# A graph network on one core: the order of the node-pair chain in the third pass, and two of eight target batches compared on the chip

## The chip, the cores and the metric

One Trainium2 chip, one of its cores, one launch. The metric is the device time of the whole program in microseconds (us). Five engines work side by side, each in its own program order, and meet at semaphores: TensorE (PE, its weight loads listed as PEld), VectorE (DVE), ScalarE (ACT), GpSimd (POOL) and SyncE (SP). Transfers are issued by SP, ACT and POOL; all of them are carried by the core's 16 DMA engines.

## The reference

Four graph layers with residual sums on 12,500 nodes of 32 features and 212,500 edges, each behind a layer norm and a relu. Cut to what matters here:

```python
h = relu(layernorm(x)); x = x + rgcn(h, src, dst, edge_type_16, edge_weight1)         # pass 0
h = relu(layernorm(x)); x = x + cheb(h, edge_index, edge_weight, W, b)                # passes 1 and 2
h = relu(layernorm(x)); x = x + relational_attention(h, src, dst, edge_type_86, ...)  # pass 3
h = relu(layernorm(x)); x = x + mean_of_neighbours(h, src, dst)                       # pass 4

def cheb(x, ...):                       # w_hat from edge_weight and the degrees
    Tx1 = prop(x); Tx2 = 2 * prop(Tx1) - x          # prop: sum over edges of w_hat * v[src] into dst
    return relu(x @ W[0] + Tx1 @ W[1] + Tx2 @ W[2] + b)
```

The third pass is the second `prop`. While it runs, nodes whose sums are whole are already finished: the layer's output, the next layer norm, and the table of messages (86 relations per node) from which the attention pass gathers.

## The kernel before, in words

Edges are sorted by target. Half of them are handled in blocks without a gather: 26 blocks in the third pass. A block's edges lie in 49 buckets by source; a one-hot matrix of the sources (128 x 128 per bucket and half, made by VectorE from numbers that SP spreads over the partitions) picks the source rows on TensorE, and a one-hot matrix of the targets (128 x 256 per bucket) adds them to the block's sums, again on TensorE. The 49 buckets go in eight **batches** (7, then seven times 6), and one batch is one **step** `q` of 0 to 7 in the loops named `pick_weighed`; four steps are a **half block** here. The other half of the edges go by GpSimd's indirect gathers, four groups for each block, at steps 0, 2, 4 and 6 (`HIDDEN`).

In the second pass VectorE makes the target one-hots (`compare_targets`, L1902) and SP stores them to DRAM (`targets_d`). In the third pass SP brings all eight batches of each block back (`return_targets`, L709) into two buffers in turn (`TO_RING`).

What one step of the third pass does, by engine:

- **VectorE** (L1923 on): compares the sources of batch q+1 (L1892, two instructions), scales the picked rows of batch q by the edge weights (L1948), subtracts high and middle parts that ScalarE has rounded (L1957, L1962), and at odd steps adds a gathered group's sums (L1666), weighs the next group (L1640) and compares its targets (L2117). At step 2 it adds the block's sums (L1912).
- **ScalarE** (L960 on): rounds the high part of batch q (L973) and the middle part of batch q-1 (L977), lays out row numbers (L907) at odd steps, and then does one of four **pieces** of a node pair.
- **TensorE** (L1329 on): one piece of a pair, the picks of batch q+3 (L1305), a gathered group at even steps (L1194), and the sums of batch q (`send`, L1325).

A **pair** is two tiles of 128 nodes; there are 49. When its sums are whole it goes through a chain that is laid by hand into the steps, at most one pair for each half block:

- VectorE ends it (L2073, step 2 or 6), ScalarE copies its sums out (`stage_pair`, L1090, same step).
- TensorE multiplies them by the weights (`sum_pair`, L1407), inside the pick that stands in its own step 3 or 7, right behind a piece. Since picks run three batches ahead, that pick is batch 6 or the next block's 2, and it waits for L1948 of batch 4 or 0.
- VectorE takes the products (`take_sums`, L2083) in step 6 or 2, ahead of that step's L1948, and at the end of that step makes the residual sum, mean and variance (`vary_pair`, L2089 to L2101). ScalarE takes the root (L1095, step 6 or 2); VectorE scales (`norm_pair`, L2107 to L2113, end of step 7 or 3).
- TensorE transposes (L1414, behind the pick in its step 6 or 2), ScalarE copies that (L1100, step 0 or 4), TensorE makes the attention's target side (L1423, L1424), ScalarE copies it (L1110).
- Pieces 0 to 3 follow in ScalarE's steps 0 to 3 or 4 to 7: two copies of the node rows (L1115, which wait until the stores of the piece two before have landed), four copies of TensorE's products (L1119), and two stores to the table, issued by ScalarE itself (L1124). TensorE makes the products of piece h (L1428, L1432) one step earlier by its own count; it waits for ScalarE's copies of piece h-1 (`s_copied`).

Behind the last block, ScalarE's and TensorE's loops go on until the pairs that are under way are done; then the last pair follows, and the attention pass starts when all stores have landed.

Of the kernel before, what the change touches and what calls it, by code (L numbers as in the profile page):

```python
# [60 lines left out]
TO_RING = {1: 2, 2: 2, 4: 4}  # L61
COMPARED = (3, 7)
RETURNED = (0, 1)
# [54 lines left out]
def gnn_kernel(nc, x, src, dst, et16, et86, ew, ew1, w0, comp0, w1, b1, w2, comp2, selfw,  # L118
# [14 lines left out]
    with ctx:  # L133
# [457 lines left out]
        def _(sp):  # L591
# [138 lines left out]
            def spread_and_return(h, ahead, soon, returned):  # L730

                s = (1, 2, 4)[h]
                n = UNIT[s] * NBATCH

                def spread(i, f, m):
                    spread_low(h, i, (f + m // n) * UNIT[s] + m % n // NBATCH, m % NBATCH)

                def give_back(i, f, m):
                    if m % n // NBATCH in returned and (s == 2 or m % NBATCH not in COMPARED):
                        return_targets(h, i, (f + m // n) * UNIT[s] + m % n // NBATCH, m % NBATCH)  # L740

                def turn(i, f, last):
                    for m in range(n):
                        if m + ahead < n or not last:
                            spread(i, f, m + ahead)
                        if m + soon < n or not last:
                            give_back(i, f, m + soon)

                for m in range(ahead):
                    spread(0, 0, m)  # L750
                for m in range(soon):
                    give_back(0, 0, m)
                with sp.Fori(0, TURNS[s] - 1) as i:
                    turn(i, 0, False)
                turn(0, TURNS[s] - 1, True)
# [94 lines left out]
        def _(act):  # L850
# [100 lines left out]
            def pick_and_lay_out(s, h):  # L951
# [8 lines left out]
                def pick_weighed(i, f, first, last):  # L960
# [4 lines left out]
                    for q in range(NBATCH + (9 if last else 0)):  # L965
# [18 lines left out]
                        if q - 1 in HIDDEN[s]:  # L984
                            lay_out_next(s, i, HIDDEN[s][q - 1], f)
                        if s == 2:
                            if q % 4 == 0 and not first:
                                next_part(act, rooted, turned, turn_pair)
                            if not first and q < NBATCH:
                                next_piece(act, q % 4, turned, built, build_piece)  # L990
                            if q in (NBATCH, NBATCH + 4):
                                next_pieces(act, range(4), turned, built, build_piece)
                            if q % 4 == 2 and not first:
                                next_part(act, made, rooted, root_pair)
                            if q % 4 == 2 and (q >= 6 or not first) and q < NBATCH + 4:
                                next_pair(act, i * TURN + (f + q // NBATCH) * TURN, made, stage_pair)
# [193 lines left out]
        def _(pe):  # L1190
# [94 lines left out]
            def pick_and_sum(s, h):  # L1285
# [43 lines left out]
                def pick_weighed(i, f, first, last):  # L1329
                    if first:  # L1330
                        for q in range(3):
                            pick(i, f, q)
                    for q in range(NBATCH):
                        if s == 1:
                            t = 4 * i + (4 * f + q // 2)
                            own_products(t) if q % 2 else turn_own(t)
                        if s == 2 and not first:
                            next_piece(pe, (q - 3) % 4, turned, built, build_piece)
                        sums = s == 2 and q % 4 == 3 and (q >= 7 or not first)
                        if q + 3 < NBATCH or not last:  # L1340
                            pick(i, f, q + 3, sums)
                        elif sums:
                            next_pair(pe, i * TURN + f * TURN, made, sum_pair)
                        if s == 2 and q % 4 == 2 and not first:
                            next_part(pe, made, turned, turn_pair)
                        if q in HIDDEN[s]:
                            multiply_group(s, i, HIDDEN[s][q], f)
                        send(i, f, q)
                    if s == 2 and last:
                        next_pieces(pe, range(1, 4), turned, built, build_piece)  # L1350
                        next_part(pe, made, turned, turn_pair)
                        next_pair(pe, i * TURN + (f + 1) * TURN, made, sum_pair)
                        next_pieces(pe, range(4), turned, built, build_piece)
                        next_part(pe, made, turned, turn_pair)
# [233 lines left out]
        def _(dve):  # L1588
# [287 lines left out]
            def pick_and_sum(s, h):  # L1876
# [4 lines left out]
                if s == 2:  # L1881
                    made, taken, varied, normed = [dve.alloc_register(f"dve_{n}") for n in ("made", "taken", "varied", "normed")]
                    for r in (made, taken, varied, normed):
                        dve.reg_mov(r, 0)
# [10 lines left out]
                def compare_targets(i, e, q):  # L1895
# [5 lines left out]
                    for k in range(n):  # L1901
                        op = V.tensor_scalar(to_oh[s][q % TO_RING[s]][:, k, :], iota2[:, :], at_f[:, e % UNIT[s], b0 + k:b0 + k + 1], None, ALU.is_equal)  # L1902
                    return op.then_inc(s_made, 1) if s == 1 else op.then_inc(s_there[q % 4], 16)

# [18 lines left out]
                def pick_weighed(i, f, first, last):  # L1923

                    def goes(q):
                        return (q >= 0 or not first) and (q < NBATCH or not last)

                    if first:
                        if s == 1:
                            start_block(i, f)  # L1930
                            dve.drain()
                        compare_sources(i, f, 0)
                    for q in range(NBATCH + ((8 if s == 2 else 4) if last else 0)):
                        if goes(q + 1):
                            compare_sources(i, f, q + 1)
                        if q < NBATCH:
                            dve.wait_ge(s_got, count(i, f, q, 3))
                        if s == 2 and q % 4 == 2 and not first:
                            next_part(dve, made, taken, take_sums)
                        if q < NBATCH:  # L1940
# [7 lines left out]
                            V.tensor_tensor(rows, of, by.unsqueeze(2).to_broadcast([P, n, D]), ALU.mult).then_inc(s_wgh, 1)  # L1948
                        if s == 1 and goes(q - 1):
                            compare_targets(i, f, q - 1)  # L1950
                        dve.drain()
                        if s == 1 and q == 0 and not first:
                            start_block(i, f)
# [28 lines left out]
                        if s == 2 and q % 4 == 2 and (q >= 6 or not first) and q < NBATCH + 4:  # L1982
                            next_pair(dve, i * TURN + (f + q // NBATCH) * TURN, made, end_pair)
                        if s == 2 and q % 4 == 2 and not first:
                            next_part(dve, taken, varied, vary_pair)
                        if s == 2 and q % 4 == 3 and not first:
                            next_part(dve, varied, normed, norm_pair)

                def pick_turn(i, f, first, last):
                    for e in range(UNIT[s]):  # L1990
# [5 lines left out]
                        for q in range(NBATCH):  # L1996
                            if q + 1 < NBATCH or e + 1 < UNIT[s] or not last:
                                compare_sources(i, n, q + 1)
                            if q == 4 and (e + 1 < UNIT[s] or not last):
                                start_block(i, n + 1)  # L2000
                            if e not in RETURNED or q in COMPARED:
                                compare_targets(i, n, q)
# [476 lines left out]
```

## Time and profile before

| what | value |
|---|---|
| time before, median of 3 runs | 7553.54 us (7550.62 to 7555.81) |
| the profiled execution's own time | 7557.19 us |
| its span | 7555.4 us |
| busy: PE, PEld, DVE, ACT, POOL | 64%, 54%, 59%, 32%, 69% of the span |
| mean granted TensorE clock | 0.644 of full speed |
| third pass, without its first start-up | about 3490 to 4757 us of the span |
| DMA over the span | 778.01 MB, mean 103 GB/s |

Busy time leaves out waits, register work and the issuing of transfers, so an engine with a low share can still be the one that sets the pace. The trace is one execution; its times are counted from the span's start.

### The profile page before, as it was taken

Reading aid. Unit: us, or ns where it says so; the run is one execution under the profiler, and the core shown is the slowest. Engines: PE = TensorE matmul, PEld = TensorE weight load, DVE = VectorE, ACT = ScalarE, POOL = GpSimd, SP = SyncE. Lnnn points to the kernel's source line nnn. Section 1 sums busy time; section 2 is a strip of 40 time slices with the busy share of each in tenths; the row PEclk is TensorE's granted clock in tenths of the full one; section 3 lists DMA queues with packets and bytes.
Section 4 is the critical chain, followed back from the end, with each engine's and each line's share of the span. In section 5 each row is a group of like instructions: output and inputs, shape, how many; then the busy total and the mean of one; then the engine's idle time right before and its main releaser. Section 6 shows DMA issues by size and latency. Waiting matters only on the chain. (4 is left out here: it accounts for less than half of the span.)

```text
span 7555.4 us, 149897 instructions
## 1 busy us (share of the span) xinstructions
PE 4797.7 (64%) x41375; PEld 4089.9 (54%) x41376; DVE 4473.8 (59%) x13819; ACT 2380.2 (32%) x7420; POOL 5213.8 (69%) x5417
## 2 busy tenths in 40 slices
PE   5333333333335677777777776777777777777888
PEld 2222222222224555556666665677777777776777
DVE  5555555557778888885555554444444444446876
ACT  4444444440002222222555555211111111113332
POOL 2777777777765777774766663677777777775774
PEclk6555555555556666666887887555555555557998
DMA  7000000000003444444898988222222222224775
GB/s 175 14 14 14 14 14 14 14 14 13 13 12 98 128 127 126 127 127 118 288 304 293 307 291 271 60 41 41 41 41 41 41 41 41 41 41 123 218 216 167
DMA packets 547178, 778.01 MB, mean 103 GB/s; under 512 B 226905, under 2 KB 383097, under 8 KB 546997
## 3 DMA queue, kind: packets, MB, share of 16 engines
q1 hardware_dynamic: 317381, 416.33, 18.1%
q0 software_dynamic: 173168, 146.14, 11.8%
q10 hardware_dynamic: 56448, 213.62, 7.2%
q8 instruction: 53, 0.87, 0.0%
q14 instruction: 128, 1.05, 0.0%
HBM read 445.42 MB, written 330.21 MB: 103 GB/s over the span
## 5 line engine op out<-in xcount | busy, mean ns | idle before, releaser
L793 POOL DMA_INDIRECT arena<-table,ibuf x3328 | 3151.2, 947 | 1237.4 <-issue 1123.1
L793 POOL DMA_INDIRECT arena<-nodes,ibuf x2080 | 2059.9, 990 | 967.6 <-issue 635.0
L1194 PE MATMUL ps_agg<-mem_a,arena 128*32 128x80 f32 (+1 forms) x3744 | 472.7, 308 | 566.7 <-DVEq L1647 511.8
L1194 PE MATMUL ps_agg<-mem_b,arena 128*32 128x80 f32 (+1 forms) x3744 | 457.4, 301 | 505.7 <-DVEq L1647 492.2
L1194 PEld LDWEIGHTS ps_agg<-mem_a,arena 128*32 128x32 f32 (+1 forms) x3744 | 414.9, 156 | 626.4 <-DVEq L1647 529.7
L1194 PEld LDWEIGHTS ps_agg<-mem_b,arena 128*32 128x32 f32 (+1 forms) x3744 | 400.5, 152 | 555.6 <-DVEq L1647 515.4
L1463 PE MATMUL ps_agg<-tbuf,msg 128*64 128x80 f32 x2496 | 373.6, 344 | 330.7 <-DVE msg L2140 330.7
L1065 ACT ACTIVATE att<-score 128x8 f32<-128x8 f32 x208 | 43.3, 208 | 1649.0 <-DVE score L2131 1649.0
L1463 PEld LDWEIGHTS ps_agg<-tbuf,msg 128*64 128x64 f32 x2496 | 336.0, 226 | 351.8 <-DVE msg L2140 351.8
L916 ACT ACTIVATE tbuf<-O,tbuf 128x49 bf16<-128x49 bf16 x1664 | 448.5, 363 | 76.7 <-DVE H L1814 76.7
L1892 DVE TENSOR_SCALAR tbuf<-idx_a,pcol 128x768 bf16<-128x768 bf16 (+1 forms) x1040 | 402.7, 429 | 93.8 <-issue 44.9
L1666 DVE TENSOR_TENSOR big<-big,ps_agg 32x80 f32 (+1 forms) x468 | 108.4, 232 | 541.9 <-PE ps_agg L1194 476.6
L2123 DVE TENSOR_TENSOR msg<-arena,ps_z 128x256 f32<-128x256 f32 x208 | 87.7, 422 | 551.6 <-DMA arena<-table,ibuf 551.6
L1640 DVE TENSOR_TENSOR arena<-arena,ew_s 128x256 f32<-128x256 f32 x416 | 177.0, 425 | 360.0 <-DMA arena<-table,ibuf 295.7
L1458 PE MATMUL ps_wide<-yw,mem_b 80*128 80x33 f32 x1680 | 380.6, 403 | 1.2 <-ACT yw L1047 1.2
L1458 PE MATMUL ps_h<-yw,mem_b 80*128 80x33 f32 x1664 | 377.0, 403 | 0.0
L1458 PEld LDWEIGHTS ps_wide<-yw,mem_b 80*128 80x128 f32 x1680 | 366.3, 331 | 19.1 <-issue 17.8
L1458 PEld LDWEIGHTS ps_h<-yw,mem_b 80*128 80x128 f32 x1664 | 362.8, 331 | 17.8 <-issue 17.8
L907 ACT COPY ibuf<-idx_a 128x8 int32 x208 | 39.7, 196 | 933.0 <-DMA arena<-table,ibuf 930.9
L1216 PE MATMUL ps_wide<-O,not_before 128*128 128x392 bf16 x156 | 82.3, 528 | 358.3 <-DVE H L1814 358.3
L1450 PE MATMUL ps_wide<-ident,tbuf 128*80 128x128 f32 x1248 | 297.7, 421 | 0.0
L2174 DVE TENSOR_TENSOR big<-big,ps_agg 64x80 f32 x208 | 47.8, 230 | 401.3 <-PE ps_agg L1463 401.3
(417 smaller groups left out, 11941.6 us busy)
## 6 DMA issues: line engine op xcount, KB each, us to landing
table<-tbuf ACTq DMA_DIRECT2D x294, 544.5 KB
idx_a<-lows_d SPq DMA_DIRECT2D x637, 192.0 KB
targets_d<-tbuf SPq DMA_DIRECT2D x182, 384.0 KB, 2.4
H<-targets_d SPq DMA_DIRECT2D x182, 384.0 KB
arena<-table,ibuf POOLq DMA_INDIRECT x3328, 2.4
O<-targets_d SPq DMA_DIRECT2D x130, 384.0 KB
table<-tbuf ACTq DMA_DIRECT2D x98, 495.0 KB
arena<-nodes,ibuf POOLq DMA_INDIRECT x2080
```

The costliest lines, as they stand in the source:

```text
L793: nc.gpsimd.indirect_dma_start(out=INTO[s][:, k, c, 0:WIDTH[s]], out_offset=None, in_=TABLE[s], in_offset=bass.IndirectOffsetOnAxis(ap=ibu ...
L916: op = nc.scalar.mul(moved[:, j, 2 + part, :], by_bucket[:, j, :], of)
L1194: last = nc.tensor.matmul(ps_agg[ROW0[s]:ROW0[s] + CHN[s], 0:WIN], narrow[:, k, c, 0:CHN[s]], onehots[b][:, c, :], start=(c == 0), stop=(c ...
L1216: nc.tensor.matmul(ps_wide[:, r, 0:392], not_before[:, :], bucket_oh[:, at], start=True, stop=False)
L1450: nc.tensor.transpose(ps_wide[0:WIN, c // 4, (c % 4) * P:(c % 4 + 1) * P], rows[:, c, :], ident[:, :])
L1458: last = nc.tensor.matmul(y_own[b][:, c, :], onehot_t[:, c, :], yw[:, :], start=True, stop=True)
L1463: last = nc.tensor.matmul(ps_agg[0:2 * D, 0:WIN], msg[:, c, :], onehots3[k][:, c, :], start=(c == 0), stop=(c == CH - 1))
L1640: V.tensor_tensor(rows, rows, by[:, of].unsqueeze(2).to_broadcast([P, CH, D]), ALU.mult)
L1666: V.tensor_tensor(into, into, ps_agg[r0:r1, 0:WIN], ALU.add)
L1892: op = V.tensor_scalar(from_oh[s][q % 2][:, a, 0:n * CAP], lows[q % RING][:, 0:n * CAP], pcol2[:, a:a + 1], None, ALU.is_equal)
L2123: V.tensor_tensor(msg[:, :, D:2 * D], gbuf[:, k, :, PAIR:PAIR + D], last_in_ps.unsqueeze(2).to_broadcast([P, CH, D]), ALU.mult)
L2174: V.tensor_tensor(into, into, ps_agg[0:2 * D, 0:WIN], ALU.add)
```

## The change

Three edits, all in the third pass (`s == 2`):

- Batches 3 and 7 of each block are compared by VectorE (six `tensor_scalar` of 128 x 256 each, issued at the next step between L1948 and the drain) and no longer brought back by SP. The third pass therefore copies the block's slot numbers to `at_f` at each block's start as well.
- Taking and varying are one part (`take_and_vary`), which VectorE runs at the end of steps 0 and 4. Scaling moves to the end of steps 1 and 5.
- TensorE's transpose moves to its steps 0 and 4, its pieces by two steps; ScalarE's copy of the transpose moves to steps 2 and 6, its root to steps 0 and 4, its pieces by two steps. Ending, staging and the sums stay where they are.

The constant, and `give_back` of SP:

```diff
-COMPARED = (3, 7)
+COMPARED = {1: range(NBATCH), 2: (3, 7), 4: (3, 7)}
...
                 def give_back(i, f, m):
-                    if m % n // NBATCH in returned and (s == 2 or m % NBATCH not in COMPARED):
+                    if m % n // NBATCH in returned and m % NBATCH not in COMPARED[s]:
```

`pick_weighed` of ScalarE:

```diff
                         if s == 2:
+                            if q % 4 == 2 and not first:
+                                next_part(act, rooted, turned, turn_pair)
+                            if not first and q < NBATCH + 2:
+                                next_piece(act, (q - 2) % 4, turned, built, build_piece)
+                            if q == NBATCH + 3:
+                                next_pieces(act, range(4), turned, built, build_piece)
                             if q % 4 == 0 and not first:
-                                next_part(act, rooted, turned, turn_pair)
-                            if not first and q < NBATCH:
-                                next_piece(act, q % 4, turned, built, build_piece)
-                            if q in (NBATCH, NBATCH + 4):
-                                next_pieces(act, range(4), turned, built, build_piece)
-                            if q % 4 == 2 and not first:
                                 next_part(act, made, rooted, root_pair)
                             if q % 4 == 2 and (q >= 6 or not first) and q < NBATCH + 4:
                                 next_pair(act, i * TURN + (f + q // NBATCH) * TURN, made, stage_pair)
```

`pick_weighed` of TensorE:

```diff
                         if s == 2 and not first:
-                            next_piece(pe, (q - 3) % 4, turned, built, build_piece)
+                            next_piece(pe, (q - 1) % 4, turned, built, build_piece)
                         sums = s == 2 and q % 4 == 3 and (q >= 7 or not first)
...
-                        if s == 2 and q % 4 == 2 and not first:
+                        if s == 2 and q % 4 == 0 and not first:
                             next_part(pe, made, turned, turn_pair)
...
                     if s == 2 and last:
-                        next_pieces(pe, range(1, 4), turned, built, build_piece)
+                        next_piece(pe, 3, turned, built, build_piece)
```

`pick_weighed` of VectorE (in `pick_turn` and `compare_targets` only the new form of the table and of a semaphore's index stands):

```diff
                     if first:
-                        if s == 1:
-                            start_block(i, f)
-                            dve.drain()
+                        start_block(i, f)
+                        dve.drain()
...
-                        if s == 2 and q % 4 == 2 and not first:
-                            next_part(dve, made, taken, take_sums)
...
-                        if s == 1 and goes(q - 1):
+                        if (q - 1) % NBATCH in COMPARED[s] and goes(q - 1):
                             compare_targets(i, f, q - 1)
                         dve.drain()
-                        if s == 1 and q == 0 and not first:
+                        if q == 0 and not first:
                             start_block(i, f)
...
-                        if s == 2 and q % 4 == 2 and not first:
-                            next_part(dve, taken, varied, vary_pair)
-                        if s == 2 and q % 4 == 3 and not first:
+                        if s == 2 and q % 4 == 0 and not first:
+                            next_part(dve, made, varied, take_and_vary)
+                        if s == 2 and q % 4 == 1 and not first:
                             next_part(dve, varied, normed, norm_pair)
+
+                def take_and_vary(t):
+                    take_sums(t)
+                    vary_pair(t)
```

## Rows read from the trace of the kernel before

**Rows 1.** Stretches, the third pass's loop: us, busy us by engine, clock, DMA share, GB/s.
```profile
3700.00:4640.00 940.00, 730.09 (x11304) 629.10 (x11303) 528.22 (x1607) 513.62 (x1555) 637.56 (x657) 0.83 0.91 299
```

**Rows 2.** Waits of the third pass: total us, times, longest us.
```profile
ACT big L1110 <- PE ps_h L1424: 89.9, 49, 4.8
ACT tbuf L1115 <- DMA table<-tbuf: 77.0, 53, 3.8
```

**Rows 3.** ScalarE in order of time, one half block: start us, us.
```profile
4132.81 0.35 ACT L973 CAST mem_a<-msg 128x192 bf16<-128x192 f32 x1 [1.30 <-issue]
...
4135.26 0.53 ACT L1110 COPY big<-ps_h 33x128 f32 x2 [1.69 <-PE ps_h L1424]
...
4139.47 0.35 ACT L973 CAST mem_b<-msg 128x192 bf16<-128x192 f32 x1 [1.22 <-DVE msg L1948]
...
4141.94 0.45 ACT L1119 COPY tbuf<-ps_z 128x330 f32<-128x330 f32 x1
...
4146.24 0.88 ACT L1115 COPY tbuf<-O 128x352 f32 x2 [1.93 <-DMA table<-tbuf]
...
4149.85 0.20 ACT L1095 ACTIVATE tdev<-tdev 128x2 f32<-128x2 f32 x1 [1.29 <-issue]
...
4151.85 0.34 ACT L973 CAST more_rows<-msg 128x192 bf16<-128x192 f32 x1
```

**Rows 4.** ScalarE, nine half blocks later, the same operation.
```profile
4339.16 0.38 ACT L973 CAST mem_a<-msg 128x224 bf16<-128x224 f32 x1 [1.71 <-issue]
```

**Rows 5.** TensorE in order of time, the half block of rows 3.
```profile
4133.97 0.63 PE L1423 MATMUL ps_h<-ht,a2a 128*97 128x128 f32 x2
...
4135.76 0.63 PE L1407 MATMUL ps_wide<-w,sums_t 128*128 128x32 f32 x4
...
4138.40 0.60 PE L1428 MATMUL ps_wide<-w2f,ht 32*128 32x396 f32 x2 [0.43 <-ACT tbuf L1119]
...
4139.14 0.32 PE L1432 MATMUL ps_wide<-rel_const,ones 1*128 1x12 f32 x4
...
4153.70 2.33 PE L1194 MATMUL ps_agg<-mem_b,arena 128*32 128x80 f32 x16
...
4157.27 0.69 PE L1423 MATMUL ps_h<-ht,a2a 128*97 128x128 f32 x2
```

**Rows 6.** TensorE, a gathered group and the sums behind it, earlier.
```profile
4095.07 1.29 PE L1194 MATMUL ps_agg<-mem_a,arena 128*32 128x80 f32 x16 [1.25 <-issue]
4096.29 0.86 PE L1325 MATMUL ps_agg<-H,mem_a 128*96 128x256 bf16 x6
```

**Rows 7.** VectorE in order of time, the half block of rows 3.
```profile
4131.22 0.35 DVE L1948 TENSOR_TENSOR msg<-ps_wide,slot_ew 128x192 f32<-128x192 f32 x1
...
4144.16 0.17 DVE L2101 TENSOR_SCALAR tdev<-tdev 128x2 f32<-128x2 f32 x1
...
4148.14 0.83 DVE L2117 TENSOR_TENSOR mem_a<-iota,drel 128x640 f32<-128x640 f32 x1 [0.23 <-issue]
4150.09 0.17 DVE L2107 RECIPROCAL tdev<-tdev 128x2 f32<-128x2 f32 x1 [1.11 <-ACT tdev L1095]
...
4151.34 0.75 DVE L1892 TENSOR_SCALAR H<-idx_a,pcol 128x768 bf16<-128x768 bf16 x2 [0.48 <-issue]
```

**Rows 8.** TensorE, the last pair's sums, in the tail.
```profile
4715.82 1.06 PE L1407 MATMUL ps_wide<-w,sums_t 128*128 128x32 f32 x4 [3.51 <-ACT sums_t L1090]
```

**Rows 9.** VectorE, taking and varying that pair.
```profile
4717.14 0.22 DVE L2083 SCALAR_TENSOR_TENSOR tsq<-ps_wide,dinv 128x64 f32<-128x64 f32 x1 [14.38 <-PE ps_wide L1407]
...
4719.40 0.17 DVE L2101 TENSOR_SCALAR tdev<-tdev 128x2 f32<-128x2 f32 x1
```

**Rows 10.** ScalarE groups of the third pass's loop: busy us, mean ns, idle before.
```profile
L1100 ACT COPY ht<-ps_h 128x128 f32<-128x128 f32 x46 | 11.9, 258 | 0.8 <-PE ps_h L1414 0.8
```

**Rows 11.** VectorE in the fifth pass: one batch of six target comparisons.
```profile
7030.55 1.25 DVE L1902 TENSOR_SCALAR O<-iota,at_f 128x256 bf16<-128x256 bf16 x6
```

**Rows 12.** DMA issues of 3700 to 4640 us: count, size of each.
```profile
H<-targets_d SPq DMA_DIRECT2D x145, 384.0 KB
```

More of the change, by code:

```diff
@@ L1881, in pick_and_sum @@
                 if s == 2:
-                    made, taken, varied, normed = [dve.alloc_register(f"dve_{n}") for n in ("made", "taken", "varied", "normed")]
-                    for r in (made, taken, varied, normed):
+                    made, varied, normed = [dve.alloc_register(f"dve_{n}") for n in ("made", "varied", "normed")]
+                    for r in (made, varied, normed):
                         dve.reg_mov(r, 0)
@@ L1902, in compare_targets @@
                         op = V.tensor_scalar(to_oh[s][q % TO_RING[s]][:, k, :], iota2[:, :], at_f[:, e % UNIT[s], b0 + k:b0 + k + 1], None, ALU.is_equal)
-                    return op.then_inc(s_made, 1) if s == 1 else op.then_inc(s_there[q % 4], 16)
+                    return op.then_inc(s_made, 1) if s == 1 else op.then_inc(s_there[q % TO_RING[s]], 16)
                 def add_block(i, e):
@@ L2000, in pick_turn @@
                                 start_block(i, n + 1)
-                            if e not in RETURNED or q in COMPARED:
+                            if e not in RETURNED or q in COMPARED[s]:
                                 compare_targets(i, n, q)
```

## The prediction

> **What bounds the kernel now.** The page's slices show the stretch in which the edit lies: from 3700 to 4640 us every engine is busy and the DMA engines nearly full. The stretches view gives it in numbers [rows 1]: TensorE 78% busy at 0.83 of its clock, GpSimd 68%, VectorE 56%, ScalarE 55%, DMA 0.91. Busy time names no bound here, so the waits come next [rows 2], and of ScalarE there are only two that matter over the pass: 89.9 us for the attention side's products, which it has itself asked for a moment before, and 77.0 us for stores that have not landed. Then ScalarE in order of time. The same operation stands at 4132.81 and, nine half blocks later, at 4339.16 [rows 3, 4]: 206.35 / 9 = 22.93 us for a half block. In the one that rows 3 show, the reader is to see that ScalarE waits for the products (1.69 us, ahead of L1110) and for stores (1.93 us, ahead of L1115), and that what lies between the other rows is its own program: copies, register work, and the issuing of two stores behind each piece, which the busy share leaves out. So ScalarE in program order sets the pace, at about 21.0 us without the store wait; the DMA engines follow closely.
>
> VectorE and TensorE have room. The sums of a pair (L1407) are released by L1948 of batch 4 or 0, which ended at 4131.57 [rows 7]; they ran from 4135.76 to 4136.39 [rows 5], because a piece and what is ahead of it stood before them on TensorE. VectorE needs them two steps later, and nobody waited.
>
> **The change part by part.**
>
> *Loads.* Batches 3 and 7 hold 12 of 49 buckets. The 145 loads of 384 KB [rows 12] and one of 448 KB beside each seven are about 66.5 MB in 940 us, of 299 GB/s x 940 us = 281 MB [rows 1], so 24%; a quarter of that is 5.8% of the DMA work, and the share falls from 0.91 to 0.86. The transfers themselves are on no chain of waits. What they can give is ScalarE's wait for stores: at least nothing, at most the 77.0 us [rows 2]. The reorder helps it too: staging stays in steps 2 and 6, where piece 0 now is, so 1.8 us (L1095 to L973, 2.00 us less the root's 0.20) [rows 3] come between the stores of piece 0 and piece 2, whose wait was 1.93. I take this wait as gone.
>
> *Compares.* A batch of six took 1.25 us [rows 11]; two make 2.5 us for a block. The copy into `at_f` has no row in this stretch: between nothing and the 0.35 us of a small ScalarE cast [rows 3], under 10 us in 26 blocks; I take nothing. Both lie in steps 0 and 4, ahead of the new take, and are hidden by its wait (next part). Without that cover they cost 26 x 2.5 = 65 us.
>
> *One part for two.* One conditional part less on VectorE in each half block, in the same cover: nothing, at most 0.5 us of it (22 us in all) if VectorE were the bound.
>
> *The chain two steps sooner.* `sum_pair` stays where it was on TensorE, behind a piece and inside the pick that waits for L1948 of step 4 (or 0). But VectorE now wants it at the end of that same step, in program order. Behind the waiting take stand its variance, all of step 5, and the source compare of step 6, for which TensorE's pick waits, behind which its transpose now stands. I follow one round from the end of the sums to the end of the next:
>
> - sums to the first operation of take: 4715.82 + 1.06 to 4717.14 [rows 8, 9], 0.26
> - take and vary: 4717.14 to 4719.57 [rows 9], 2.43
> - step 5 up to the end of L2117: 4144.33 to 4148.97 [rows 7], 4.64
> - scaling, up to the next L1892: 4150.09 to 4151.34 [rows 7], 1.25 (the loop's jump is in it)
> - L1892, both [rows 7], 0.75; so far 9.33
> - TensorE's pick and transpose: end of L1892 at 4152.09 to L1194 at 4153.70 [rows 5, 7], 1.61
> - the gathered group and the block's sums, up to L1423: 4153.70 to 4157.27, 3.57 at the half clock [rows 5]; 2.15 at the full one (1.29 + 0.86, rows overlapping) [rows 6]
> - L1423 to ScalarE's L1110: 4133.97 to 4135.26 [rows 3, 5], 1.29
> - L1110, piece 0 and its stores, up to the next L973: 4135.26 to 4139.47 [rows 3], 4.21
> - reading the pair count and staging [rows 3], 1.8
> - L973, L977, piece 1's copies: 4139.47 to 4142.39 [rows 3], 2.92
> - piece 2 on TensorE (4138.40 to 4139.46) and the sums (0.63) [rows 5], 1.69
>
> The sum is 25.15 us, or 26.57 with the slow group. Every step of it waits for the one ahead of it, and it is longer than ScalarE's 22.93: VectorE, which ran ahead, now falls into step with the slowest order. Seen from ScalarE: it waits for L1948 of step 6, for the transpose, and longest for L1423, since a gathered group and a block's sums now stand between transpose and products.
>
> The group's duration is the clock's: 1.29 us and 2.33 us for the same 16 matmuls are the levels of 2.4 and 1.2 GHz, and 0.83 granted [rows 1] means about two thirds of the stretch at the full level, which gives 25.15 + 1.42 / 3 = 25.6 us. The Trainium skill (TensorE: Matmul & The Clock Gate, Part 1: The HAM clock gate) says that the gate goes by how busy TensorE has lately been. It speaks against the change: TensorE would stand still while VectorE takes and varies, and by the rule the round would be 26.57 throughout. No row shows the new order.
>
> I take 25.3, under 25.6 because the jump in the fourth term falls only once in a block: +2.4 us for a half block, between +1.9 and +3.6. Of 46 pairs in the loop [rows 10] 44 follow upon another: 44 x 2.4 = +106 us.
>
> *The tail.* At the loop's end a pair is two pieces further: 2 x 3.7 us (4.21 less L1110) [rows 3], -8 us; nothing at least, a half block (23 us) at most.
>
> Together 7557.2 (the profiled execution) + 106 - 8 = 7655 us. That execution is 3.7 us above the median shown, so 7652 us.
>
> **The rivals.**
>
> A, faster: the sums are there in time. It decides at one place, whether L1407 ends before VectorE comes to the end of step 0 or 4. If so, no wait is added, the compares lie in steps that were short, and the store wait goes: 7553.5 - 77 - 8 = 7468 us, with half the wait gone 7507. For it speak the 77.0 us [rows 2] and that VectorE arrives later by the compares. Against it: the sums ended 4.8 us after L1948 [rows 5, 7]; VectorE comes to the end of the step after 1.25 us of compares and about 1 us of subtractions, and the piece ahead of the sums is still there.
>
> B, faster: the DMA engines are the true pace. Then 5.8% less work shortens the 940 us by up to 55 us, with the tail 7490 us. For it speaks 0.91 [rows 1]; against it that ScalarE's own program is 21.0 of 22.93 us. Beside this, the Trainium skill (DMA: Bandwidth & Descriptors, Issuing engines are not separate DMA queues) says that transfers of all issuers run on the same 16 engines and interleave; by that rule SP's bytes and ScalarE's stores are one sum, and the stores would gain by SP's loads.
>
> C, slower, but by VectorE's work alone: 65 us of compares on the path, less the tail: 7611 us. Against it stand VectorE's 56% [rows 1].
>
> D, no change: the new wait is as long as the removed one, 7553 us within 15.
>
> **How the numbers follow.** Forecast 0.58, A 0.17, B 0.08, C 0.08, D 0.09. About 0.2% (15 us) is what a measurement of this kernel can tell from no change. Faster by more: 0.25; within: 0.09; slower by more: 0.66. The forecast's own range is 44 x 1.9 less 23 to 44 x 3.6 less 8: 7615 to 7705 us. Cases of both signs have weight, so the range reaches down into A and B and leaves out A's full gain: 7485 to 7705 us.
>
> **What would show it.** Right: VectorE's L2083 is released by L1407 after some us of idle time in nearly all half blocks; ScalarE's wait for stores is nearly gone; its waits for L1424, and for L1948 of steps 2 and 6, grow; a half block takes 25 to 26 us; the clock of the stretch falls; SP's loads go from 208 to 156. The tail is one half pair shorter. Wrong: L2083 starts without idle time, or a half block stays under 23 us; then the round has a shorter way than I found. If it is slower while L2083 does not wait, C holds.

## The result and the profile after

The changed kernel takes 7683.69 us (median of four runs, 7677.23 to 7688.87) against 7554.68 us before (four runs): a ratio of 1.0169, 95% interval 1.0154 to 1.0185. It is slower, by 129 us; the forecast was 7652 us, its own range 7615 to 7705 us.

Where the time went is read from three marks: VectorE's first scaling of the third pass (L1948 before, L1945 after), ScalarE's first and last tanh of the attention pass (L1065), and the span. In the view of one line the columns are count, shortest, median and longest duration in ns, and the start of the first and the last in us. The profiled execution before:

```profile
L1948 DVE TENSOR_TENSOR msg<-ps_wide,slot_ew x208: 337/357/393, 3492.0 to 4644.1; 128x192 f32<-128x192 f32 x78, 128x224 f32<-128x224 f32 x26
...
L1065 ACT ACTIVATE att<-score x208: 208/208/209, 4755.9 to 6823.4; 128x8 f32<-128x8 f32 x104
```

and after:

```profile
L1945 DVE TENSOR_TENSOR msg<-ps_wide,slot_ew x208: 338/358/392, 3497.5 to 4757.7; 128x192 f32<-128x192 f32 x78, 128x224 f32<-128x224 f32 x26
...
L1065 ACT ACTIVATE att<-score x208: 208/208/209, 4860.6 to 6928.3; 128x8 f32<-128x8 f32 x104
```

From the first scaling to the last the third pass takes 1260.2 us where it took 1152.1: +108.1. From there to the first tanh 102.9 instead of 111.8: -8.9. Both together, first scaling to first tanh, are 1363.1 against 1263.9: **+99.2 us in the third pass**. The attention pass is the same (+0.2), the start of the third pass is 5.5 us later, and from the last tanh to the end of the span (7686.2 us, before 7555.4) it takes 757.9 us instead of 732.0: **+25.9 us in the fifth pass**, of whose code the change alters nothing that runs.

The stretch that [rows 1] show, in the same view after:

```profile
3700.00:4640.00 940.00, 680.18 (x10305) 586.82 (x10306) 531.31 (x1714) 468.00 (x1406) 585.82 (x602) 0.78 0.79 256
```

Every engine but VectorE, which has the compares (531.31 us, 528.22 before), does less in the same 940 us; the clock is 0.78 (0.83), the DMA share 0.79 (0.91). Nobody is full, so the waits have to be read. Those of the pass on ScalarE and VectorE, to be held against [rows 2]:

```profile
ACT big L1110 <- PE ps_h L1424: 155.4, 49, 4.8
...
ACT tbuf L1119 <- PE ps_wide L1432: 95.8, 42, 2.5
...
ACT tbuf L1115 <- DMA table<-tbuf: 11.0, 11, 1.6
```
```profile
DVE tsq L2084 <- PE ps_wide L1407: 204.4, 49, 14.3
```

The take (L2084) waits for the sums (L1407) of all 49 pairs, 204.4 us in all, of which 14.3 are the last pair's in the tail. The store wait fell from 77.0 to 11.0 us, the wait for L1424 rose from 89.9 to 155.4, and piece 3's copies wait 95.8 us for their products (L1432), which before was:

```profile
ACT tbuf L1119 <- PE ps_wide L1432: 7.0, 11, 1.3
```

One round, from the end of the sums to the end of the next, in order of time. TensorE:

```profile
4122.81 0.63 PE L1407 MATMUL ps_wide<-w,sums_t 128*128 128x32 f32 x4
...
4127.03 1.14 PE L1305 MATMUL ps_wide<-arena,H 128*128 128x32 bf16 x36 [3.59 <-DVE H L1892]
...
4129.56 1.03 PE L1428 MATMUL ps_wide<-w2f,ht 32*128 32x396 f32 x2
...
4133.85 2.04 PE L1194 MATMUL ps_agg<-mem_a,arena 128*32 128x80 f32 x16
4135.81 0.97 PE L1325 MATMUL ps_agg<-H,mem_a 128*96 128x256 bf16 x7
4136.61 0.38 PE L1423 MATMUL ps_h<-ht,a2a 128*97 128x128 f32 x2
...
4143.45 1.29 PE L1194 MATMUL ps_agg<-mem_b,arena 128*32 128x80 f32 x16 [0.65 <-issue]
...
4148.01 0.63 PE L1407 MATMUL ps_wide<-w,sums_t 128*128 128x32 f32 x4
```

VectorE:

```profile
4123.69 0.23 DVE L2084 SCALAR_TENSOR_TENSOR tsq<-ps_wide,dinv 128x64 f32<-128x64 f32 x1 [3.92 <-PE ps_wide L1407]
...
4125.97 0.17 DVE L2102 TENSOR_SCALAR tdev<-tdev 128x2 f32<-128x2 f32 x1
...
4129.98 0.83 DVE L2118 TENSOR_TENSOR mem_b<-iota,drel 128x640 f32<-128x640 f32 x1 [0.23 <-issue]
...
4131.40 0.81 DVE L1892 TENSOR_SCALAR H<-idx_a,pcol 128x768 bf16<-128x768 bf16 x2
...
4141.14 1.26 DVE L1902 TENSOR_SCALAR H<-iota,at_f 128x256 bf16<-128x256 bf16 x6
...
4148.88 0.22 DVE L2084 SCALAR_TENSOR_TENSOR tsq<-ps_wide,dinv 128x64 f32<-128x64 f32 x1 [4.13 <-PE ps_wide L1407]
```

ScalarE, the answer to [rows 3]:

```profile
4131.52 0.89 ACT L1119 COPY tbuf<-ps_wide 128x396 f32<-128x396 f32 x2 [2.29 <-PE ps_wide L1432]
...
4137.61 0.53 ACT L1110 COPY big<-ps_h 33x128 f32 x2 [2.58 <-PE ps_h L1424]
...
4143.43 0.41 ACT L1090 COPY sums_t<-big 128x256 f32 x1 [2.83 <-issue]
4143.74 0.35 ACT L973 CAST more_rows<-msg 128x192 bf16<-128x192 f32 x1
...
4146.21 0.45 ACT L1119 COPY tbuf<-ps_z 128x330 f32<-128x330 f32 x1
```

The reader can walk it: sums end 4123.44, take 4123.69, variance ends 4126.14, the next step up to L2118 ends 4130.81 (step 1 here, step 5 in the prediction's half block), L1892 ends 4132.21, TensorE's group begins 4133.85, L1423 at 4136.61, L1110 at 4137.61, staging at 4143.43, piece 1's copies end at 4146.66, next sums end at 4148.64. That is 25.20 us, without a step that could start earlier in its engine's program order; VectorE stands 4.13 us ahead of the take, with the compare (1.26 us) already behind it.

### The profile page after: what moved, and what is told of

It reads as the page before. It is cut to its first block and busy times, and to the rows that moved or that the text cites. A ratio compares the mean times of both kernels' runs of the same rounds, so it can differ in the third digit from the quotient of the medians.

```text
span 7686.2 us, 149932 instructions
## 1 busy us (share of the span) xinstructions
PE 4825.9 (63%) x41375; PEld 4113.3 (54%) x41376; DVE 4539.7 (59%) x14157; ACT 2386.6 (31%) x7420; POOL 5211.9 (68%) x5417
## 5 line engine op out<-in xcount | busy, mean ns | idle before, releaser
L1194 PE MATMUL ps_agg<-mem_a,arena 128*32 128x80 f32 (+1 forms) x3744 | 498.5, 319 | 518.7 <-DVEq L1647 509.4
L1194 PEld LDWEIGHTS ps_agg<-mem_a,arena 128*32 128x32 f32 (+1 forms) x3744 | 438.3, 163 | 586.7 <-DVEq L1647 527.3
L1194 PE MATMUL ps_agg<-mem_b,arena 128*32 128x80 f32 (+1 forms) x3744 | 416.5, 283 | 522.2 <-DVEq L1647 498.1
L1194 PEld LDWEIGHTS ps_agg<-mem_b,arena 128*32 128x32 f32 (+1 forms) x3744 | 363.2, 141 | 564.3 <-DVEq L1647 521.3
L1065 ACT ACTIVATE att<-score 128x8 f32<-128x8 f32 x208 | 43.3, 208 | 1643.4 <-DVE score L2132 1643.4
L1892 DVE TENSOR_SCALAR tbuf<-idx_a,pcol 128x768 bf16<-128x768 bf16 (+1 forms) x1040 | 401.6, 429 | 116.0 <-issue 67.5
L1428 PE MATMUL ps_wide<-w2f,ht 32*128 32x396 f32 x784 | 237.9, 651 | 102.7 <-ACT tbuf L1119 102.7
```

The lines of the kernel that those rows point to most:

```text
L1194: last = nc.tensor.matmul(ps_agg[ROW0[s]:ROW0[s] + CHN[s], 0:WIN], narrow[:, k, c, 0:CHN[s]], onehots[b][:, c, :], start=(c == 0), stop=(c ...
L1428: nc.tensor.matmul(made_banks[bank][:, 0:n * PAIR], ht[quarter(g), :], w2f[quarter(g), 2 * r:2 * (r + n), :].rearrange("p r c -> p (r c)") ...
L1892: op = V.tensor_scalar(from_oh[s][q % 2][:, a, 0:n * CAP], lows[q % RING][:, 0:n * CAP], pcol2[:, a:a + 1], None, ALU.is_equal)
```

## The experiments

All are kernels of this pair, timed beside the kernel before. The expectations count a "stretch" from 3400 us to the first tanh (1356 us before); the table has the third pass from its first scaling to the first tanh, and the fifth pass from the last tanh to the end, both read from the rows shown above for each profiled execution. These are single executions: kernels whose third pass is the same program differ in it by about 5 us (before and e4, after and e3) and by up to 19 us (e6, e9, e10 and e11).

| run | median us | ratio to before, 95% | third pass | fifth pass |
|---|---|---|---|---|
| before | 7553 to 7565 by run | 1 | 1263.9 | 732.0 |
| after | 7683.69 | 1.0169 (1.0154 to 1.0185) | 1363.1 | 757.9 |
| e1 sums first | 7625.04 | 1.0087 (1.0071 to 1.0104) | 1287.8 | 760.2 |
| e2 compares alone | 7607.00 | 1.0057 (1.0039 to 1.0074) | 1252.9 | 782.6 |
| e3 after, code moved | 7691.78 | 1.0178 (1.0161 to 1.0195) | 1357.8 | 754.2 |
| e4 before, code moved | 7580.34 | 1.0030 (1.0018 to 1.0041) | 1258.5 | 750.1 |
| e5 chain alone | 7710.35 | 1.0203 (1.0186 to 1.0220) | 1381.5 | 759.5 |
| e6 early piece | 7554.49 | 1.0000 (0.9990 to 1.0009) | 1240.6 | 752.9 |
| e7 earlier piece | 7645.27 | 1.0125 (1.0108 to 1.0142) | 1312.8 | 752.1 |
| e8 before, early piece | 7576.99 | 1.0028 (1.0018 to 1.0038) | 1281.1 | 728.6 |
| e9 as e6, code not moved | 7555.94 | 1.0003 (0.9993 to 1.0012) | 1233.8 | 756.6 |
| e10 as e9, one compare in pass 5 | 7532.85 | 0.9975 (0.9966 to 0.9985) | 1236.6 | 739.9 |
| e11 as e9, none | 7545.24 | 0.9992 (0.9982 to 1.0001) | 1221.4 | 754.8 |
| e12 merge alone | 7793.55 | 1.0309 (1.0288 to 1.0331) | 1488.2 | 730.1 |

**e1: break the round at the sums.** TensorE, in the changed kernel:

```
+ if sums and (q + 3 < NBATCH or not last):
+     pe.wait_ge(s_wgh, ...step 4 or 0...); carry_wait(pe)
+     next_pair(pe, ..., made, sum_pair)
  next_piece(pe, (q - 1) % 4, ...)
- pick(i, f, q + 3, sums)
+ pick(i, f, q + 3)
```

> The changed kernel, with one edit on TensorE: in steps 3 and 7 the sums of a pair (L1407) stand ahead of piece 2's products and of the pick, behind the same wait for the scaling of step 4 or 0. Theory 1 (lock-step: the take of the pair waits for sums that stand behind pieces 1 and 2): the round of 25.2 us loses piece 1 (2.92 us) and piece 2 on TensorE (1.06 us) and comes to about 21.3 us, less than ScalarE's own half block; VectorE's wait ahead of the take falls from 204 us to under 60, the half block from 25.5 to 22 or 23 us, the third pass by 44 x 2.5 = 110 us or more, and the time from 7684 to about 7575 us. Rival (two compared batches on VectorE's path): VectorE's work is the same, so the time stays within 25 us of 7684. Rival (the transpose and the products behind a gathered group): the wait only moves to L1424, half of the gain at most, 7630 us.

Measured: 7625 us, and 75 us of the 99 in the third pass come back. VectorE's work is the same as in the changed kernel, so the first rival is out. The theory's cause holds, its sizes do not: the half block is 23.9 us in most of the pass, not 22 or 23, and the take still waits, 122.0 us where under 60 were expected. In the loop of the changed kernel, and in e1:

```profile
DVE tsq L2084 <- PE ps_wide L1407: 179.9, 46, 4.3
```
```profile
DVE tsq L2088 <- PE ps_wide L1411: 122.0, 45, 3.7
```
```profile
ACT big L1110 <- PE ps_h L1428: 129.1, 45, 4.6
```

The second rival's time, 7630 us, is what came. L1110's wait did not grow as it said (147.6 us in the loop of the changed kernel), but the link that it names remains: transpose, gathered group, block sums, then the products that L1110 waits for, which e6 takes up.

**e2: the compares without the chain.** The kernel before, and of the change only the loads and compares (`COMPARED`, `give_back`, `compare_targets`, `start_block`).

> The kernel before with the compares alone: batches 3 and 7 of the third pass are compared by VectorE, their loads are gone, and the chain stays where it was, in its two parts. Theory 1 (all of the loss is the order of the chain): no take waits for its sums, the third pass is not longer than before; with the store wait of 77 us as its room the time lies between 7480 and 7555 us. Rival (compares on the path): 26 x 2.5 = 65 us more, 7620 us. In the fifth pass VectorE's code lies elsewhere; if its place matters (the other two kernels), up to 26 us more come from there, to be read from that pass alone.

The third pass is 11 us shorter, within what single executions differ by, and the first tanh comes at 4761.3 us (4755.9 before): no 65 us, and no 77 us either. The store wait, in the stretch 3700 to 4640 us of this run, of the kernel before and of e4, whose third pass is that of the kernel before, in this order:

```profile
ACT tbuf L1115 <- DMA table<-tbuf: 43.5, 39, 2.1
```
```profile
ACT tbuf L1115 <- DMA table<-tbuf: 54.2, 39, 2.4
```
```profile
ACT tbuf L1115 <- DMA table<-tbuf: 43.3, 37, 2.3
```

With all loads e4 has the same wait as e2, so what a quarter less of one stream gives the stores is not seen above the scatter. The Trainium skill (DMA: Bandwidth & Descriptors, Issuing engines are not separate DMA queues) says that transfers of all issuers share the engines. No run here shows the stores gaining by fewer loads. The 50 us by which the whole is slower lie in the fifth pass (below).

**e5: the chain without the compares.** The changed kernel with `2: ()` in `COMPARED`, and 25 empty instructions.

> The changed kernel's chain, with all eight target batches of the third pass loaded as before (no compares by VectorE there), and 25 empty instructions on VectorE ahead of the attention loop, so that its code of the fifth pass lies exactly where it lies in the kernel before. Theory 1 (the loss is the order of the chain, the compares lie in the wait for the sums): VectorE's wait ahead of the take grows by what the compares took, the half block stays 25 to 25.7 us, the third pass stays 85 to 110 us longer than before. Rival (the two compared batches cost the time): the third pass is at most 40 us longer than before. Place of the code: at the same place as in the kernel before the fifth pass takes 732 us again, the whole 7655 us; if something else decides, 757 us and 7680 us.

The third pass is 118 us longer than before, 18 more than with the compares. So the compares are not the cause, the chain alone is enough. That taking them away makes it worse, beyond the range given, was not foreseen. The take's wait in the loop grows, from 179.9 to 202.2 us, but by less than the compares took (52 x 1.26 us); VectorE waits more for ScalarE's rounding instead (L1954, 150.6 us against 79.0). From 3700 to 4640 us the granted clock is 0.74 against 0.78. Whether the clock, the loads or the scatter lengthens the round stays open.

```profile
DVE tsq L2084 <- PE ps_wide L1407: 202.2, 46, 6.6
```

**e6, e7, e9: the next link.** On top of e1, piece 0's products right behind the gathered group (e6, e9), or right behind the transpose (e7), and no longer at the start of the next step:

```
  next_part(pe, made, turned, turn_pair)      # steps 0, 4
+ next_piece(pe, 0, ...)                      # here in e7
  multiply_group(...)
+ next_piece(pe, 0, ...)                      # here in e6, e9
  send(i, f, q)
```

> e1_sums_first with one more edit on TensorE: piece 0's products (L1427, L1428 there) stand right behind the gathered group of steps 0 and 4, ahead of that step's block sums, instead of at the start of the next step; and 245 empty instructions on VectorE ahead of the attention loop (its code of the fifth pass 256 instructions further than in the kernel before). Theory (in e1 the round was held by transpose, group and block sums ahead of the products, half block 23.9 us): ScalarE's wait ahead of L1110, 129 us in e1, loses 0.85 to 1.6 us per half block, the half block is 22.3 to 23.1 us, and the stretch from the third pass's start to the first tanh falls from e1's 1386 us to 1325 to 1345 us, under the 1356 us before. Rival (VectorE's wait for the sums still holds the round): less than 15 us of gain. Place of the code: fifth pass 732 us if 256 instructions are the period, 757 us if not; the whole 7545 or 7570 us.

> As e6_early_piece, but piece 0's products stand ahead of the gathered group too (right behind the transpose), and without the empty instructions. Theory: ScalarE's wait ahead of L1110 also loses the group, 1.3 to 2.3 us; half block 21 to 22.3 us, the stretch 1275 to 1315 us, the whole 7520 to 7560 us with 26 us for the fifth pass's code. Rival: TensorE now stands still until ScalarE has copied the transpose, and the group that VectorE adds comes later; within 20 us of e6_early_piece's stretch, or longer.

> e6_early_piece without its 245 empty instructions; nothing else differs. Theory: the empty instructions cost nothing and change nothing in the third pass: stretch from the third pass's start to the first tanh 1340 to 1350 us, the fifth pass 752 to 760 us with instruction blocks loaded in each turn, the whole 7550 to 7575 us. Rival (the third pass depends on where VectorE's later code lies): the stretch is more than 15 us off 1346.

e6 and e9 bring the third pass to 1240.6 and 1233.8 us, 23 and 30 us shorter than before; the first tanh comes at 4747.0 and 4733.8 us, the stretch is 1347 us (2 more than expected) and 1334 us (6 less). L1110's and the take's waits in e6, and the stretch 3700 to 4640 us of e9:

```profile
ACT big L1110 <- PE ps_h L1430: 90.4, 44, 4.3
```
```profile
DVE tsq L2090 <- PE ps_wide L1413: 120.5, 42, 5.4
```
```profile
3700.00:4640.00 940.00, 743.88 (x11525) 643.85 (x11518) 595.34 (x1915) 526.88 (x1588) 646.96 (x664) 0.82 0.85 288
```

So with the sums and piece 0's products both moved, the change no longer costs anything in its own pass. The take still waits about as long as in e1 (120.5 and 122.0 us): the round is shorter, not gone. What the chain's new place gives by itself is not told, since 23 and 30 us are little above the scatter and e2 alone has 11. In e7 the theory failed and the rival held: TensorE stands still until ScalarE has copied the transpose, in every half block, and the pass is 72 us longer than in e6.

```profile
PE ps_h L1429 <- ACT ht L1100: 59.9, 46, 2.2
```

**e8: the same edit in the old order.** Piece 0's products behind the group in steps 2 and 6 of the kernel before.

> The kernel before with one edit on TensorE: piece 0's products stand behind the gathered group of steps 2 and 6 and ahead of that step's block sums, instead of at the start of the next step. VectorE's program is that of the kernel before. Theory (ScalarE's program order is the pace, and its wait for L1424, 82 to 90 us in the pass, lies on it): 0.85 to 1.3 us of the 1.9 us per half block go, the half block falls from 22.9 to about 22, the whole by 25 to 55 us to 7500 to 7530 us; the wait for stores may take up to half of it. Rival (the DMA engines at 0.91 are the pace): within 12 us of 7557.

Both were wrong: 20 us slower. ScalarE's wait for the products hardly fell (81.5 us in the loop before), because TensorE reached them before ScalarE had copied the transpose (TensorE's wait for that was 5.3 us before), and what stands behind them came later: VectorE's wait for the pick ahead of the take grew from 13.5 to 74.6 us. ScalarE's and TensorE's rows:

```profile
ACT big L1110 <- PE ps_h L1426: 77.4, 44, 3.7
```
```profile
PE ps_h L1425 <- ACT ht L1100: 31.1, 29, 1.9
```

**e3, e4: the fifth pass.** After, 5 blocks of instructions were loaded in each turn of that pass and VectorE stood ahead of L1892 with nothing to wait for. e4 is the kernel before with 13 empty instructions on VectorE ahead of the attention loop, e3 the changed kernel with 117.

> The kernel before with 13 empty instructions (drains) on VectorE ahead of the attention loop, which puts VectorE's code of the fifth pass at the very place that it has in the changed kernel. Theory (place of the code): the fifth pass gets the stall of the changed kernel, +26 us, 7581 us. Rival (the stall belongs to the change of the third pass): 7555 us.

> The changed kernel with 117 empty instructions (drains) on VectorE ahead of the attention loop, so that VectorE's code of the fifth pass lies 128 instructions (8 KB) further than in the kernel before. Theory (place of the code: in the changed kernel it lies 12 instructions further than before, and VectorE stands 1.7 to 2.8 us once in each turn of the fifth pass with nothing to wait for, while 5 blocks of instructions are loaded per turn, none before): the stall goes, a turn falls from 48.6 to 46.2 us, and the time from 7684 to about 7658 us. Rival (something that the third pass leaves behind, or chance): the fifth pass stays 26 us longer than before, 7684 us.

e4 shows that the place of the code is enough: 13 instructions that run once cost 24 us, 18 of them read in the fifth pass. Waits and DMA queues (blocks, MB, share) from the last tanh on, before:

```profile
DVE tbuf L1892 <- issue: 9.8, 27, 0.9
...
q14 instruction: 13, 0.11, 0.0%
```

after:

```profile
DVE tbuf L1892 <- issue: 32.4, 41, 2.8
...
q14 instruction: 62, 0.51, 0.2%
```

and e4:

```profile
DVE tbuf L1892 <- issue: 31.8, 39, 3.4
...
q14 instruction: 63, 0.52, 0.3%
```

The idle time without a releaser grows by 22.6 us after and by 22.0 us in e4; in e2, whose fifth pass is 50 us longer, it is 58.4 us, 48.6 more. e3 missed: a shift of 128 instructions, as I counted them in the built program, did not bring the old state back; nor did 256 in e6, nor the same count as before in e5. Among the kernels whose loop of the fifth pass is that of the kernel before, the two others with 13 blocks there, e8 and e12, take 728.6 and 730.1 us; all with 62 or 63 take 750 us or more.

**e10, e11: a shorter loop.** e9 with one batch (7), or none, instead of two compared by VectorE in the returned blocks of the fifth pass: `4: (7,)` and `4: ()` in `COMPARED`.

> e9_early_plain with one batch (7) instead of two (3 and 7) compared by VectorE in the returned blocks of the fifth pass, the other loaded: 12 compares and, as built, 36 instructions fewer in VectorE's loop body and the code around it, and two loads of 384 KB more per turn. Theory (the loop of the fifth pass no longer fits into what VectorE keeps of its code, and a shorter one does): the block loads of each turn vanish, and VectorE is free of 12 x 0.29 = 3.5 us in a turn of 48.6; the fifth pass falls from 757 to 700 to 732 us, the whole to 7500 to 7535 us. Rival (DMA, 0.72 to 0.73 busy there, and the gathers behind it take the place): the fifth pass stays at 745 us or more.

> As e10_early_one with no batch compared in the returned blocks of the fifth pass: 24 compares fewer per turn than e9_early_plain, four more loads of 384 KB. Theory: no block loads in the turns, VectorE free of 7 us of 48.6; if VectorE is the pace the fifth pass is 660 to 700 us, the whole 7450 to 7500 us. Rival (the DMA engines: 4 x 0.39 MB more per turn beside 10.5 MB is 15% more, 0.72 to 0.83): the fifth pass is no shorter than in e10_early_one, or longer by up to 25 us.

In both the block loads of the turns are gone; e10:

```profile
DVE tbuf L1898 <- DMA idx_a<-lows_d: 40.0, 53, 2.3
...
DVE tbuf L1898 <- issue: 10.4, 29, 0.9
...
q14 instruction: 12, 0.10, 0.0%
```

The fifth pass falls by 17 us in e10, less than expected, and by 2 us in e11, where the rival held: VectorE now waits for its own loads (L1898 for `lows_d`, 8.9 us in e9, 40.0 in e10, 58.4 in e11). SP issues them as it does the target loads; that the added target loads delay them is argued, not shown. e10 is the fastest of all, 0.25% under the kernel before (interval 0.15 to 0.34%).

**e12: the merge alone.** The kernel before with take and vary as one part in steps 2 and 6:

```
+ if s == 2 and q % 4 == 2 and not first:
+     next_part(dve, made, varied, take_and_vary)
  ...end_pair...
- next_part(dve, made, taken, take_sums)      # ahead of the scaling
- next_part(dve, taken, varied, vary_pair)    # behind end_pair
```

> The kernel before with the merge alone: take and vary are one part, in steps 2 and 6 where the variance stood, ahead of the count of the next pair; the chain's steps, the loads and TensorE's and ScalarE's programs are unchanged. Theory 1 (the merge costs nothing, only the two steps do): the stretch from the third pass's start to the first tanh stays 1350 to 1363 us (1356 before). Rival (the one long part is itself what delays VectorE): 20 us longer or more. VectorE's code of the fifth pass lies elsewhere, so that pass may take 732 or 757 us: the whole 7545 to 7585 us.

The slowest of all, 224 us more in the third pass. The rival's time came, but by the rows not for its reason: now it is this pass whose code is loaded anew in each block. The wait on VectorE over the pass, and the queue from 3700 to 4640 us:

```profile
DVE H L1892 <- issue: 277.7, 79, 11.7
```
```profile
q14 instruction: 85, 0.70, 0.2%
```

Before, the same wait was 23.5 us: 254 us more, which covers the 224. That the loading is the cause is read from these rows; no kernel has the merge alone with its code at another place. A cost of the merge of its own is not seen, and e9, which has the merge too, is 30 us shorter than before in this pass.

## Why the prediction was right

**Store wait, loads.** "I take this wait as gone": 77.0 to 11.0 us. But the fewer loads did not do it: from 3700 to 4640 us it is 0.9 us in the changed kernel and 2.0 in e5, which keeps all loads, while e2, without the chain, has 43.5. In e9, whose pass is not longer than before, it is 19.9. So the new order and the longer pass took it, and as a gain in time it never showed.

**Compares.** Hidden by the take's wait, as said: a batch took 1.26 us, the take still stood 4.13 us, and e5 is not faster without them. Rival C is out.

**The faster rivals.** A decided at one place, whether the sums end before VectorE wants them: they do not, in any half block that the waits show. B wanted up to 55 us from 5.8% less DMA work: e2 has that work (DMA share 0.85 from 3700 to 4640 us) and is 11 us shorter in the pass.

**The chain two steps sooner.** The mechanism is the one predicted, step by step. By the round shown above: 0.25 (0.26 forecast), 2.45 (2.43), 4.67 (4.64), 0.59 (1.25: no loop's jump in this one), 0.81 (0.75), pick and transpose 1.64 (1.61), group and block sums 2.76 (2.15 to 3.57), to L1110 1.00 (1.29), piece 0 with its stores and staging 6.13 (6.01), piece 1 2.92 (2.92), piece 2 and sums 1.98 (1.69). Sum 25.20. The terms as the prediction lists them add up to 25.00 us, not 25.15 (and to 26.42 with the slow group, not 26.57); 25.3 was taken. Single terms miss by up to 0.66 us both ways and cancel, so part of the agreement is luck; the mean of the 43 rounds from one take to the next is 25.33. From first to last scaling the pass is +108 us, forecast +106. The causes are shown by e1 and e6: with the sums ahead of piece 2, 75 us return, and with piece 0's products ahead of the block sums the rest. That ScalarE's own program was the pace before, from which the prediction set out, is not shown: e8, built on it, came out 20 us slower.

**The clock.** It fell as said, 0.83 to 0.78. In the round shown the group behind the transpose takes 2.04 us, between 1.29 and 2.33, and the next group 1.29; most rounds are 25.2 to 25.7 us, so the slow group does not stand in each of them. The granted clock of a stretch does not give a group's time either: 16 matmuls of L1194 took 1.93 us on average before (1316 in 158.79 us, at 0.83) and 1.79 after (1328 in 148.22 us, 3700 to 4740 us, at 0.77). The Trainium skill (TensorE: Matmul & The Clock Gate, Part 1: The HAM clock gate) has the gate go by how busy TensorE has been recently. The clock fell in the direction that this gives; that TensorE's standing still for the take is the reason is not shown, for e1 does more in the same 940 us than the changed kernel (10974 matmuls, 752.83 us busy, against 10305 and 680.18) and has 0.75.

**The tail.** -8.9 us, forecast -8.

**What the signs missed.** I expected ScalarE's waits for L1948 of steps 2 and 6 to grow; they did not (all its waits for that line fell from 122.7 to 57.0 us), its lost time went to L1424 (+65.5 us) and to piece 3's products (95.8 us), which stand on TensorE behind a pick that waits for VectorE behind the take (3.59 us at 4127.03). I had not followed that arm.

**What was outside the sum.** 98 us of the change were forecast (106 less 8) and 99.2 came. Of the 32 us by which the forecast was low, 26 are the fifth pass, which no step of the prediction reaches: I took an unchanged pass as costing the same. Its code was only moved. Most of the rest is the third pass's later start (5.5 us). That the range, made for the round, was wide enough to hold these 32 us is luck.

## What to carry to other kernels

Before a step of a chain is moved sooner on one engine, follow the round from its first release to its own next one through every engine's program order: if it is longer than the pace of the loop, the move makes that round the pace, and more slack elsewhere does not help; then break it at the link where one queue holds the wanted work behind work that nobody waits for yet (e1, e6). Where a loop is long, look in the DMA queues for instruction blocks that recur in each turn, before and after: an edit elsewhere can add or remove them, and an experiment that changes the amount of code must be read pass by pass.

## What the runs showed of the hardware

The blocks on queue 14 are of 8 KB (0.51 MB in 62). In the fifth pass they are VectorE's code: e4's edit, on VectorE alone, took them from 13 to 63. A loop that does not stay loaded pays in every turn: VectorE stands 1.7 to 2.8 us once a turn in the fifth pass (DMA engines 0.72 busy) and up to 11.7 us in the third pass of e12 (0.73 from 3700 to 4640 us). In the first pass of the kernel before the same queue has 51 blocks between 500 and 1500 us; whose code they are is not shown:

```profile
q14 instruction: 51, 0.42, 0.1%
```

With 12 compares fewer in each turn the loop of the fifth pass stayed loaded (e10), and 13 instructions ahead of an unchanged one put it out (e4). The Trainium skill (Advanced Engine Details and Errata, Sequencer and Instruction Queues) gives an engine's instruction cache (TensorE's apart) as 32 KB in two lines of 16 KB. The block read here is half of that line; how much of a loop stays loaded, no run here shows. From which place on it no longer fits stays open: e3, e5 and e6 show only that my count of instructions in the built program does not tell it.
